# Routing the second batch inside the first chunk's stages

## The chip, the cores and the metric

One core of a Trainium2 chip runs the program. The metric is the device time of one execution in microseconds (us), median of several runs; lower is better. PE is TensorE, DVE VectorE, ACT ScalarE, POOL GpSimd, SP the engine that issues the DMAs here.

## What is computed

```python
x = L0_attn_x                                   # 2 x 1024 x 256, float32
x = x + 0.5 * ffn(layernorm(x))                 # stage "f = 0" of the kernel
x = x + attention(layernorm(x))                 # 16 heads of 128, causal, rope
x = x + 0.5 * ffn(layernorm(x))                 # "f = 1", same weights

def ffn(x):                                     # 8 experts, top 2, rank 16, hidden 704
    gate_logits = einsum('bsd,ed->bse', x, gate_w)
    topw, sel = top_k(gate_logits, 2)
    topw = softmax(topw, axis=1)                # over the 1024 tokens of a batch, for each of the 2 slots
    base_up, base_gate = xt @ w_up.T, xt @ w_gate.T
    for e in range(8):
        c = sum(where(sf == e, wf, 0), axis=1)
        h_e = silu(base_up + 2 * (xt @ up_A[e].T @ up_B[e].T)) * (base_gate + 2 * (xt @ gate_A[e].T @ gate_B[e].T))
        mixed_h += c * h_e
        lora_down += 2 * (c * h_e @ down_A[e].T @ down_B[e].T)
    return mixed_h @ w_down.T + lora_down
```

The softmax of the router runs along the tokens, so that a batch's weights need a maximum and a sum over all of its 1024 tokens, and these lie in all 128 partitions. The two batches need nothing of each other.

## The kernel before

The 2048 tokens are four chunks of 512 (chunks 0 and 1 are batch 0, chunks 2 and 3 batch 1). Every float32 matmul is made of three in rounded form: a number is split into a high part (`..._h`, a copy by ACT) and a low part (`..._l`, a subtraction by `low`, line 314, on POOL or DVE), and `product` (lines 1278 to 1280) multiplies high by high, low by high and high by low. The names below are followed by what they stand for in the profile: `xn` the normed tokens, `xnT_h/l` the same turned, `w_h/l` the feed-forward weights (a small block 0 with router and low-rank weights, then blocks 1 to 6, one for each stage), `um_h/l` the low-rank products times the expert mask, `hid_h/l` and `mixed_h/l` what a stage hands to the down products.

Each feed-forward part has an **opening** and four chunks of six **stages** (m = 0 to 5). The opening norms and turns the chunks (L1291), makes the router's logits (L1304 ends each group), turns them (L1314), and DVE runs the routing chain in `router` (L923 to L958: top two, index, maximum, shift, sum, mask `cm`). Twice the chain goes to POOL for a reduction over the partitions (`partition_all_reduce`, L524 for the maximum, L527 for the sum; `part` in, `whole` out), and once to ACT for the exponent. Then `cm_pad` is turned (L1352), spread over the ranks (L1358 to L1362, kept by ACT in `spread`) and multiplied with the low-rank products into four `um` tiles, whose low parts POOL makes. Only then can PE run the four low-rank products of stage 0 and, after them, start stage 1.

In a stage, PE makes for each of two experts slots up and gate sums; ACT applies silu, DVE multiplies (`hid`), ACT and POOL split `hid` (two `hid_l`) and `mixed` (one `mixed_l`), and PE uses them one stage later: in stage m + 1 it runs `down_a(m, 0)`, `down_a(m, 1)` (waits on `hid_low`) and `down(m)` (waits on `mixed_low`). POOL has besides these, in the first chunk, the low parts of the weight blocks (`w_l`), and in stages 3 and 4 two `um_l` each for the next chunk. Each engine works its queue strictly in the order in which the code lists it; there is no planner. PE's order is in `slot_a`, `slot_b` and `ffn_chunk`.

The second opening follows attention. The last head pair is followed by `DRAIN_STEPS` = 9 steps (t = 32 to 40) which finish the last tiles, and the norms of chunks 0 to 2 and the first weight blocks are worked in there by step numbers (`STATS_AT`, `NORM_AT`, `TURN_AT`, `DRAIN_SPLIT_AT`).

## Time and profile before

| | |
|---|---|
| median of 3 runs | 1500.9 us (1499.84 to 1502.98) |
| profiled execution: its own time | 1501.39 us |
| its span, first to last instruction | 1499.6 us |
| PE busy | 95% of the span |
| DVE, ACT, POOL busy | 71%, 60%, 52% |
| mean granted TensorE clock | 0.985 of full speed |

Busy shares are means over the whole span. A granted clock of 1.00 is 2.4 GHz, 0.5 is 1.2 GHz; a value between is a mean over a stretch that had both.

### The profile page before, as it was taken

Reading aid. Unit: us, or ns where it says so; the run is one execution under the profiler, and the core shown is the slowest. Engines: PE = TensorE matmul, PEld = TensorE weight load, DVE = VectorE, ACT = ScalarE, POOL = GpSimd, SP = SyncE. Lnnn points to the kernel's source line nnn. Section 1 sums busy time; section 2 is a strip of 40 time slices with the busy share of each in tenths; the row PEclk is TensorE's granted clock in tenths of the full one; section 3 lists DMA queues with packets and bytes.
Section 4 is the critical chain, followed back from the end, with each engine's and each line's share of the span. In section 5 each row is a group of like instructions: output and inputs, shape, how many; then the busy total and the mean of one; then the engine's idle time right before and its main releaser. Section 6 shows DMA issues by size and latency. Waiting matters only on the chain.

```text
span 1499.6 us, 25599 instructions
## 1 busy us (share of the span) xinstructions
PE 1420.6 (95%) x8912; PEld 1265.2 (84%) x8912; DVE 1058.1 (71%) x2368; ACT 906.9 (60%) x1881; POOL 786.6 (52%) x701
## 2 busy tenths in 40 slices
PE   5899999699999999999999999999999987899998
PEld 4688888588999899999989998999899975788886
DVE  7567776877767776777677777776776776575665
ACT  3534443577767767777677667776776653444433
POOL 4555444355555555565555555555555543655443
PEclk9899999899999999999999999999999999999999
DMA  4000001000000000000000000000000030000000
GB/s 165 1 1 1 1 1 50 22 8 16 8 8 8 15 8 8 15 8 8 15 1 8 23 1 8 22 1 8 8 1 2 1 110 1 0 15 1 15 15 15
DMA packets 11422, 23.40 MB, mean 16 GB/s; under 512 B 928, under 2 KB 5024, under 8 KB 11168
## 3 DMA queue, kind: packets, MB, share of 16 engines
q1 hardware_dynamic: 11296, 21.78, 4.4%
q8 instruction: 72, 1.18, 0.3%
q14 instruction: 54, 0.44, 0.1%
HBM read 19.68 MB, written 2.10 MB: 15 GB/s over the span
## 4 chain that ended last, share of the span: by engine, by line
PE 84%; DVE 11%; issue 3%; ACT 1%; POOL 1%; DMA 0%; DVEq 0%; ACTq 0%; POOLq 0%
PE ps L1278 24%; PE ps L1280 24%; PE ps L1279 24%; PE ps L1619 9%; DVE ps L1217 2%; DVE pT_l L314 1%; DVE mixed L1020 1%; DVE hid L1010 1%; PE ps L1291 1%; DVE stats L870 1%; DVE hid L997 0%; DVE spread L889 0%; POOL um_l L314 0%; DVE xn L889 0%; DVE part_sum L1036 0%
## 5 line engine op out<-in xcount | busy, mean ns | idle before, releaser
L597 POOL TENSOR_SCALAR probs<-probs,inv_sum 128x128 f32<-128x128 f32 (+7 forms) x256 | 213.2, 833 | 383.0 <-DVE inv_sum L1173 382.9
L1217 DVE CUSTOM_DVE_ANT_0 ps<-ps,causal 128x128 f32<-128x128 f32 (+7 forms) x256 | 195.0, 762 | 210.9 <-PE ps L1280 209.2
L825 ACT ACTIVATE probs<-ps,neg_max 128x128 f32<-128x128 f32 (+7 forms) x256 | 189.1, 739 | 79.3 <-DVE neg_max L1217 79.3
L314 POOL TENSOR_TENSOR hid_l<-hid,hid_h 128x512 fp32r<-128x512 f32 x80 | 107.5, 1344 | 182.8 <-ACT hid_h L680 182.8
L314 DVE TENSOR_TENSOR pT_l<-ps,pT_h 128x512 fp32r<-128x512 f32 (+3 forms) x384 | 200.7, 550 | 2.3 <-ACT pT_h L804 1.9
L804 ACT ACTIVATE pT_h<-ps 128x512 fp32r<-128x512 f32 (+3 forms) x384 | 174.3, 490 | 37.2 <-PE ps L1619 34.7
L586 POOL TENSOR_TENSOR rot_sin<-swapped,rope 128x512 f32<-128x512 f32 x128 | 165.4, 1293 | 54.7 <-ACT swapped L781 54.7
L1619 PE MATMUL ps<-ident,probs 128*128 128x128 f32 x1152 | 170.6, 275 | 21.7 <-DVE pT_l L314 19.3
L1280 PE MATMUL ps<-pT_h,v_l 128*128 128x256 f32 (+1 forms) x640 | 179.2, 280 | 0.0
L1279 PE MATMUL ps<-pT_l,v_h 128*128 128x256 f32 (+1 forms) x640 | 179.1, 280 | 0.0
L1278 PE MATMUL ps<-pT_h,v_h 128*128 128x256 f32 (+1 forms) x640 | 178.2, 278 | 0.8 <-DVE oA_l L314 0.8
L314 POOL TENSOR_TENSOR qk<-rot,qk 128x512 fp32r<-128x512 f32 x124 | 159.3, 1285 | 0.0
L1619 PEld LDWEIGHTS ps<-ident,probs 128*128 128x128 f32 x1152 | 128.8, 141 | 33.4 <-issue 28.1
L1278 PE MATMUL ps<-qk,qk 128*128 128x384 f32 (+5 forms) x384 | 150.8, 393 | 0.0
L997 DVE TENSOR_TENSOR hid<-ps,spread 128x512 f32<-128x512 f32 x80 | 55.3, 691 | 109.2 <-PE ps L1280 108.8
L1280 PE MATMUL ps<-qk,qk 128*128 128x384 f32 (+5 forms) x384 | 131.4, 342 | 0.0
L1279 PE MATMUL ps<-qk,qk 128*128 128x384 f32 (+5 forms) x384 | 131.0, 341 | 0.0
L673 ACT ACTIVATE up_act<-ps 128x512 f32<-128x512 f32 (+1 forms) x96 | 56.9, 593 | 117.7 <-PE ps L1280 117.7
L1278 PEld LDWEIGHTS ps<-pT_h,v_h 128*128 128x128 f32 x640 | 121.5, 190 | 6.5 <-DVE pT_l L314 1.4
L1279 PEld LDWEIGHTS ps<-pT_l,v_h 128*128 128x128 f32 x640 | 121.5, 190 | 5.3
L1280 PEld LDWEIGHTS ps<-pT_h,v_l 128*128 128x128 f32 x640 | 121.6, 190 | 0.0
L780 ACT ACTIVATE swapped<-ps 64x512 f32<-64x512 f32 x128 | 76.2, 595 | 63.9 <-DVE rot L1154 61.2
(184 smaller groups left out, 4068.4 us busy)
## 6 DMA issues: line engine op xcount, KB each, us to landing
w_raw<-attn_w SPq DMA_DIRECT2D x32, 256.0 KB, 2.7
w_in<-ffn_w SPq DMA_DIRECT2D x12, 576.0 KB, 8.6
x_sb<-x_in SPq DMA_DIRECT2D x4, 512.0 KB, 5.5
out<-x_sb SPq DMA_DIRECT2D x3, 512.0 KB, 2.9
rope<-rope_w SPq DMA_DIRECT2D x1, 1024.0 KB, 7.9
w_in<-ffn_w SPq DMA_DIRECT2D x2, 264.0 KB, 4.9
expand_raw<-expand_w SPq DMA_DIRECT2D x2, 256.0 KB, 7.8
out<-x_sb SPq DMA_DIRECT2D x2, 256.0 KB, 2.1
```

What stands on the lines that cost most here:

```text
L314: return eng.tensor_tensor(dst, src, high.bitcast(F32), ALU.subtract)
L586: pool.tensor_tensor(rot_sin[:], swapped[:], rope[:, 1, 512 * ch:512 * ch + 512], ALU.mult)\
L597: pool.tensor_scalar(probs[s % 4][:, 0:n], probs[s % 4][:, 0:n], inv_sum[:, s % 4:s % 4 + 1], 1.0, ALU.mult, ALU.mult).then_inc(probs_read ...
L673: act.activation(up_act[0:rows, j], ps[0:rows, bank, :], ACT.Silu).then_inc(silu_done, 1)
L780: act.activation(swapped[0:64], ps[64:128, bank, :], ACT.Copy)
L804: act.activation(pT_h[i // 2 % 2][:, slot:slot + count, half:half + P], ps[:, bank, 0:P * count].rearrange("p (a b) -> p a b", a=count), A ...
L825: act.activation(probs[t % 4][:, 0:a * n].rearrange("p (a n) -> p a n", a=a), view, ACT.Exp, bias=neg_max[:, t % 4:t % 4 + 1], scale=-1.0, ...
L1217: dve.tensor_tensor_reduce(out=view, in0=view, in1=causal[:, SEQ - a * n:].rearrange("p (a n) -> p a n", a=a), scale=-SCALE, scalar=HUGE, ...
L1278: pe.matmul(dst, w[0], x[0], start=start, stop=False, skip_group_check=skip)
L1279: pe.matmul(dst, w[0], x[1], start=False, stop=False, skip_group_check=skip)
L1280: return pe.matmul(dst, w[1], x[0], start=False, stop=stop, skip_group_check=skip)
L1619: ins = pe.transpose(ps[:, bank, P * k:P * k + P], probs[s % 4][:, P * kt:P * kt + P], ident[:])
```

## The change

Each opening now routes batch 0 alone: chunks 0 and 1 are normed, their logits made and their routing chain run; the chain of batch 1 (chunks 2 and 3) is cut into four pieces (`route_pick`, `route_shift`, `route_sum`, `route_weigh`) that DVE runs in stages 1 to 4 of chunk 0. The norm of chunk 3 and the logits of chunks 2 and 3 go into stage 0. Each chain now has ten links instead of a common twelve, each reduction covers one batch (2 columns instead of 4), and there are four reductions in a feed-forward part where there were two. In the first part, input and weight loads alternate; two of the first four `um_l` are made by DVE (`um_first_low`); one weight block fewer is split ahead of stage 0 (`EARLY_SPLITS` 3 for 4) and so one more in the stages. In the second part, norms of chunks 0 and 1, logits, batch 0's chain, low-rank products, the first up and gate sums and the mask are worked into steps 20 to 39 of the last head pair. Buffers are placed anew.

```diff
-EARLY_SPLITS = 4
+EARLY_SPLITS = 3
-ROUTE_CHAIN, ROUTE_MAX, ROUTE_SHIFTED, ROUTE_SUMMED = 12, 6, 7, 8
+ROUTE_CHAIN, ROUTE_INDEX, ROUTE_MAX, ROUTE_SHIFTED, ROUTE_SUMMED = 10, 2, 4, 5, 6
...
+STATS_AT = [20, 21, 23, 25, 35, 37, 39]
+AGGREGATE_AT = [21, 25, 37]
+NORM_AT = [(23, 24), (26, 27), (38, 39)]
+TURN_AT = [(25, 25), (28, 30)]
+SPLIT_AT = [27, 34, 38]
+LOGITS_AT, TURN_LOGITS_AT = 32, 33
+PICK_AT, SHIFT_AT, SUM_AT, WEIGH_AT = 34, 36, 37, 38
+LOW_RANK_AT, BASE_AT, MASK_AT = (35, 36), (37, 38), 39
```

On POOL:

```diff
+            def route_reduce(f, b, k):
+
+                of = slice(2 * b, 2 * b + 2)
+                pool.wait_ge(route_chain, ROUTE_CHAIN * (2 * f + b) + (ROUTE_MAX, ROUTE_SUMMED)[k])
+                pool.partition_all_reduce(whole[:, k, of], part[:, k, of], P,
+                                          (bass.bass_isa.ReduceOp.max, bass.bass_isa.ReduceOp.add)[k])\
                     .then_inc(route_whole, 1)
...
                     hid_low_part(g, m, 1)
                     mixed_low_part(g, m)
+                    if c == 0 and m in (1, 3):
+                        route_reduce(f, 1, m // 2)
...
+                    layer_norm(0, 0)
+                    layer_norm(1, 1)
+                    split_ffn(f, 0)
+                    layer_norm(2, 0)
+                    number_experts()
+                    split_ffn(f, 1)
+                    route_reduce(f, 0, 0)
+                    route_reduce(f, 0, 1)
+                    split_ffn(f, 2)
+                layer_norm(2 * CHUNKS * f + 3, 1)
+                for s in (1, 3):
                     um_low_part(CHUNKS * f, s)
...
+                        if t == PICK_AT + 1:
+                            route_reduce(1, 0, 0)
+                        if t == SUM_AT + 1:
+                            route_reduce(1, 0, 1)
```

On DVE, in `ffn_chunk` and ahead of it:

```diff
+                    if c == 0 and m == 0:
+                        layer_norm_low(2 * CHUNKS * f + 3, 3, LN_BANKS[f][3])
...
+                    if c == 0 and m == 1:
+                        route_pick(f, 1)
+                    if c == 0 and m == 2:
+                        route_shift(f, 1)
+                    if c == 0 and m == 4:
+                        route_weigh(f, 1)
...
+                    if c == 0 and m == 3:
+                        route_sum(f, 1)
...
+            def first_setup(f):
+                g = CHUNKS * f
+                mask_low_part(g, FIRST_MASK_BANK[f])
+                mask_low_rank(g, UM_UP)
+                mask_low_rank(g, UM_UP_STEP)
+                um_first_low(g, UM_UP)
+                mask_low_rank(g, UM_GATE)
+                mask_low_rank(g, UM_GATE_STEP)
+                um_first_low(g, UM_GATE)
```

On PE, in `slot_a` (first piece) and `slot_b`:

```diff
+                if c == 0 and m == 0:
+                    if f == 1:
+                        router_logits(f, 2)
+                    pe.wait_ge(um_raw, 4 * g + 4)
+                    layer_norm(2 * CHUNKS * f + 3, xn_of(3, f), LN_BANKS[f][3])
                 if c < CHUNKS - 1:
                     if m == 1:
+                        if c == 0:
+                            turn_logits(f, 1)
...
+                if c == 0 and m == 0:
+                    router_logits(f, 3)
```

What stands in POOL's queue around the first part's reductions, before (`w_l` weight blocks, `um_l`, `hid_l`, `mixed_l` as above; the rows that say only ISA have no operands and belong to the instruction behind them):

```order
L524 ISA
L524 ISA whole<-part 128x4 [waits route_chain]
L527 ISA whole<-part 128x4 [waits route_chain]
L314 ISA
L314 TENSOR_TENSOR um_l<-part_sum,um_h 128x512 [waits um_high] x4
L314 TENSOR_TENSOR hid_l<-hid,hid_h 128x512 [waits hid_high]
L314 TENSOR_TENSOR w_l<-w_in,w_h 128x1152 [waits w_high]
```

And now the same engine in stages 1 to 3 of the first chunk (L318 is `low`, L548 the reduction):

```order
L318 TENSOR_TENSOR mixed_l<-mixed,mixed_h 128x512 [waits mixed_high]
L548 ISA
L548 ISA whole<-part 128x2 [waits route_chain]
L318 ISA
L318 TENSOR_TENSOR hid_l<-hid,hid_h 128x512 [waits hid_high]
L318 TENSOR_TENSOR w_l<-w_in,w_h 128x1152 [waits w_high]
L318 TENSOR_TENSOR hid_l<-hid,hid_h 128x512 [waits hid_high]
L318 TENSOR_TENSOR mixed_l<-mixed,mixed_h 128x512 [waits mixed_high]
L318 TENSOR_TENSOR hid_l<-hid,hid_h 128x512 [waits hid_high]
L318 TENSOR_TENSOR um_l<-part_sum,um_h 128x512 [waits um_high] x2
L318 TENSOR_TENSOR w_l<-w_in,w_h 128x1152 [waits w_high]
```

The two reductions stood together, between one pair of bare ISA rows, ahead of all stages; a reduction with a pair of its own now stands between `mixed_l` of stage 1 and `hid_l` of stage 2, and another such trio between `mixed_l` of stage 3 and the `um_l` of stage 4.

POOL's queue ahead of the second part, before (the end of attention, `probs` being its tiles, and the second opening):

```order
L314 TENSOR_TENSOR w_l<-w_in,w_h 128x1152 [waits w_high]
L514 TENSOR_TENSOR rstd<-var_eps,minus_half 128x4 [waits ln_var]
L572 IOTA expert_i 128x8 [waits y_added]
L524 ISA
L524 ISA whole<-part 128x4 [waits route_chain]
L527 ISA whole<-part 128x4 [waits route_chain]
L314 ISA
L314 TENSOR_TENSOR um_l<-part_sum,um_h 128x512 [waits um_high] x4
```

And now:

```order
L553 IOTA expert_i 128x8 [waits pv_done]
L318 TENSOR_TENSOR w_l<-w_in,w_h 128x1152 [waits w_high]
L548 ISA
L548 ISA whole<-part 128x2 [waits route_chain]
L536 ISA
L536 TENSOR_TENSOR rstd<-var_eps,minus_half 128x4 [waits ln_var]
L548 ISA
L548 ISA whole<-part 128x2 [waits route_chain]
L318 ISA
L318 TENSOR_TENSOR w_l<-w_in,w_h 128x1152 [waits w_high]
L536 TENSOR_TENSOR rstd<-var_eps,minus_half 128x4 [waits ln_var]
L318 TENSOR_TENSOR um_l<-part_sum,um_h 128x512 [waits um_high] x2
```

The norm's `rstd` of chunk 2 now stands between the two reductions and has a bare ISA row on either side of it; a weight block and a second `rstd` stand between the sum and the first `um_l`.

## Rows read from the trace of the kernel before

**Rows 1.** The page: busy time (part 1) and the chain that ended last (part 4).

```profile
PE 1420.6 (95%) x8912; PEld 1265.2 (84%) x8912; DVE 1058.1 (71%) x2368; ACT 906.9 (60%) x1881; POOL 786.6 (52%) x701
...
PE 84%; DVE 11%; issue 3%; ACT 1%; POOL 1%; DMA 0%; DVEq 0%; ACTq 0%; POOLq 0%
```

**Rows 2.** Busy time by engine, 40 to 60 us; then granted clock, DMA share, GB/s.

```profile
40.00:60.00 20.00, 15.67 (x47) 10.41 (x47) 11.09 (x12) 9.54 (x16) 10.96 (x7) 0.66 0.00 0
```

**Rows 3.** Timeline of POOL, first opening: start, us, instruction, idle before it.

```profile
17.85 2.66 POOL L314 TENSOR_TENSOR w_l<-w_in,w_h 128x1152 fp32r<-128x1152 f32 x1
...
36.61 0.39 POOL L524 PARTITION_ALL_REDUCE whole<-part  x1 [5.53 <-DVE part L932]
38.07 0.52 POOL L527 PARTITION_ALL_REDUCE whole<-part  x1 [1.08 <-DVE part L942]
45.75 2.50 POOL L314 TENSOR_TENSOR um_l<-part_sum,um_h 128x512 fp32r<-128x512 f32 x2 [7.16 <-ACT um_h L655]
```

**Rows 4.** Timeline of POOL, second opening.

```profile
1266.19 0.39 POOL L524 PARTITION_ALL_REDUCE whole<-part  x1 [12.55 <-DVE part L932]
1267.65 0.52 POOL L527 PARTITION_ALL_REDUCE whole<-part  x1 [1.08 <-DVE part L942]
1275.44 2.49 POOL L314 TENSOR_TENSOR um_l<-part_sum,um_h 128x512 fp32r<-128x512 f32 x2 [7.26 <-issue]
```

**Rows 5.** Timeline of ACT: rounding of the first um_h, both openings.

```profile
43.68 1.30 ACT L655 ACTIVATE um_h<-part_sum 128x512 fp32r<-128x512 f32 x2 [0.16 <-DVE part_sum L984]
...
1272.94 1.30 ACT L655 ACTIVATE um_h<-part_sum 128x512 fp32r<-128x512 f32 x2
```

**Rows 6.** Timeline of DVE: first maxima, first mask; late y sum, second mask.

```profile
35.34 0.28 DVE L932 TENSOR_REDUCE part<-top 128x2 f32<-128x16 f32 x2
...
39.74 0.23 DVE L973 COPY cm_pad<-cm 128x128 f32<-128x128 f32 x1
...
1236.87 0.69 DVE L1206 TENSOR_TENSOR x_sb<-ps,x_sb 128x512 f32<-128x512 f32 x1
...
1269.31 0.23 DVE L973 COPY cm_pad<-cm 128x128 f32<-128x128 f32 x1
```

**Rows 7.** Timeline of PE: first low-rank product and start of stage 1, both openings.

```profile
47.15 0.77 PE L1278 MATMUL ps<-um_h,w_h 128*128 128x512 f32 x1 [2.17 <-POOL um_l L314]
...
53.89 0.63 PE L1278 MATMUL ps<-xnT_h,w_h 128*128 128x512 f32 x1
...
1276.84 0.77 PE L1278 MATMUL ps<-um_h,w_h 128*128 128x512 f32 x1 [3.25 <-POOL um_l L314]
...
1283.58 0.41 PE L1278 MATMUL ps<-xnT_h,w_h 128*128 128x512 f32 x1
```

**Rows 8.** Timeline of POOL in the first chunk, stages 1 to 4.

```profile
69.01 1.29 POOL L314 TENSOR_TENSOR mixed_l<-mixed,mixed_h 128x512 fp32r<-128x512 f32 x1
...
74.13 2.72 POOL L314 TENSOR_TENSOR w_l<-w_in,w_h 128x1152 fp32r<-128x1152 f32 x1 [1.10 <-ACT w_h L633]
...
83.21 3.45 POOL L314 TENSOR_TENSOR um_l<-part_sum,um_h 128x512 fp32r<-128x512 f32 x2
...
89.14 2.98 POOL L314 TENSOR_TENSOR um_l<-part_sum,um_h 128x512 fp32r<-128x512 f32 x2
```

**Rows 9.** Timeline of PE in the first chunk: stages 3 and 5.

```profile
79.17 0.40 PE L1278 MATMUL ps<-hid_h,w_h 128*128 128x512 f32 x1
...
97.27 0.39 PE L1278 MATMUL ps<-w_h,mixed_h 128*128 128x256 f32 x1
...
98.79 0.40 PE L1278 MATMUL ps<-um_h,w_h 128*128 128x512 f32 x1
...
100.17 0.39 PE L1278 MATMUL ps<-xnT_h,w_h 128*128 128x512 f32 x1
```

**Rows 10.** Timeline of PE: after an idle stretch, and at full clock.

```profile
1249.80 1.94 PE L1291 MATMUL ps<-ident,xn 128*128 128x128 f32 x8 [5.29 <-DVE xn L889]
...
1257.76 1.04 PE L1291 MATMUL ps<-ident,xn_odd 128*128 128x128 f32 x8
```

More of the change, by code:

```diff
@@ L155, in build @@
             cm = sbuf(st, "cm", [P, TILES, MASK_ROWS])
+            hid_h = sbuf(st, "hid_h", [P, 2, CHUNK], F32R)
+            hid_l = sbuf(st, "hid_l", [P, 2, CHUNK], F32R)
+            hid = sbuf(st, "hid", [P, 2, CHUNK])
+            sbuf(st, "before_values", [P, 48])
             cm_pad = sbuf(st, "cm_pad", [P, CT, P])
+            top_at = sbuf(st, "top_at", [P, TILES, 8], U32)
+            expert_i = sbuf(st, "expert_i", [P, EXPERTS], I32)
+            expert_f = sbuf(st, "expert_f", [P, EXPERTS])
+            part = sbuf(st, "part", [P, 3, 2 * BATCH])
+            whole = sbuf(st, "whole", [P, 2, 2 * BATCH])
+            part_sum = sbuf(st, "part_sum", [P, 2, CHUNK])
+            mixed = sbuf(st, "mixed", [P, CHUNK])
             spread = sbuf(st, "spread", [P, 2, 4, CHUNK])
@@ L1045, in dm_low_part, with um_first_low, first_setup @@
                 low(dve, dm_l[:], part_sum[:, 0], dm_h[:]).then_inc(dm_low, 1)
-            def first_setup(g):
-                pad_mask(g, 0)
-                mask_low_part(g, FIRST_MASK_BANK)
-                for s in range(4):
-                    mask_low_rank(g, s)
+            def um_first_low(g, s):
+                dve.wait_ge(um_high, 4 * g + s + 1)
+                low(dve, um_l[:, g % 2, s], part_sum[:, s % 2], um_h[:, g % 2, s]).then_inc(um_low_first, 1)
+            def first_setup(f):
+                g = CHUNKS * f
[6 more added lines that the diff above has]
+                um_first_low(g, UM_GATE)
             def ffn_chunk(f, c):
@@ new lines, in prepare_ffn @@
+            def prepare_ffn(t):
+                for j, at in enumerate(STATS_AT):
+                    if t == at:
+                        stats_pair(j)
+                for c, at in enumerate(AGGREGATE_AT):
+                    if t == at:
+                        aggregate(2 * CHUNKS + c, c % 2)
+                for c, steps in enumerate(NORM_AT):
+                    for half, at in enumerate(steps):
+                        if t == at:
+                            if c == 0 and half == 0:
+                                dve.wait_ge(proj_ready, UNITS * 4 * PAIRS - 1)
+                            layer_norm(2 * CHUNKS + c, c, c % 2, xn, 0, range(2 * half, 2 * half + 2))
+                for c, steps in enumerate(TURN_AT):
+                    for kt, at in enumerate(steps):
+                        if t == at + 1:
+                            layer_norm_low(2 * CHUNKS + c, c, LN_BANKS[1][c], [kt])
+                if t == PICK_AT - 1:
+                    dve.wait_ge(pv_done, 16 * (PAIRS - 1) + 8)
+                    dve.memset(cm_pad[:], 0.0)
+                if t == PICK_AT:
+                    dve.wait_ge(proj_ready, UNITS * 4 * PAIRS)
+                    route_pick(1, 0)
+                if t == SHIFT_AT:
+                    route_shift(1, 0)
+                if t == SUM_AT:
+                    route_sum(1, 0)
+                if t == WEIGH_AT:
+                    route_weigh(1, 0)
+                    pad_mask(CHUNKS, 0)
@@ L1256, in attention @@
                     if last:
-                        for c in range(EARLY_NORMS):
-                            norm_early(2 * CHUNKS + c, c, t - STEPS)
+                        prepare_ffn(t)
             ffn(0)
@@ L1666, in attention @@
                     else:
+                        if last and t == LOGITS_AT:
+                            pe.wait_ge(exp_done, STEPS * PAIRS - 1)
+                            router_logits(1, 0)
                         if t < STEPS:
@@ L1669, in attention @@
                         side(p, t, first, last)
+                    for c, steps in enumerate(TURN_AT if last else ()):
+                        for kt, at in enumerate(steps):
+                            if t == at:
+                                bank = LN_BANKS[1][c][kt]
+                                bank_free(bank)
+                                layer_norm(2 * CHUNKS + c, xn_of(c, 1), LN_BANKS[1][c], [kt])
+                                bank_user[bank] = "norm", KT * (2 * CHUNKS + c) + kt
                     chunk = chunk_of_step(p, t, PV_LAG, first)
```

453 lines of the change are left out of this document (234 added, 219 removed).

## Prediction

> **What bounds the kernel now.** I read the page first. Its busy times and its chain of work that ended last [rows 1] say that PE is the bound: 95% busy, and 84% of the chain. So the whole time is PE's work plus the stretches in which PE stands still or runs at a low clock. The change removes no matmul to speak of (order of work, not its amount), so only those stretches can move.
>
> The windows show where they are: in the two openings. From 40 to 60 us PE is busy for 15.67 us of 20, and at a mean granted clock of 0.66, that is mostly at the 1.2 GHz level [rows 2]. The timeline of PE gives the marks that I use: in the first opening the first low-rank product starts at 47.15 and stage 1 at 53.89, in the second at 1276.84 and 1283.58 [rows 7]. Both firsts wait for POOL's `um_l`.
>
> Then POOL's own timeline, because both marks point there. Before the first `um_l` POOL idles 7.16 us in one opening and 7.26 in the other, counted from the end of the second reduction [rows 3, 4]. What `um_l` needs, the first of two `um_h` of ACT, which take 1.30 us together, was there after 43.68 + 0.65 = 44.3 and 1272.94 + 0.65 = 1273.6 [rows 5]. POOL started 1.4 and 1.9 us after that. The delay behind its input differs by 0.4, the delay behind the reduction by 0.1: the interval belongs to POOL itself. In the order of instructions a bare ISA row stands just there, between reduction and `um_l`. I read it as POOL exchanging the code that it runs, with a price of **7.2 us on the way out** of the reduction. On the way in another bare row stands ahead of the reduction: in the first opening it starts 5.53 us after POOL's instruction before it and 1.0 us after DVE's maxima, which end at 35.34 + 0.28 = 35.62 [rows 3, 6], while the sum behind it, for which nothing is exchanged, only waited for DVE, 1.08 us in both openings. In the second opening POOL had idled 12.55 us, and no such delay shows [rows 4]. So **5.5 us on the way in**, hidden where POOL has nothing to do. A visit to a reduction costs POOL 5.5 + 0.4 + 7.2 = 13.1 us, during which it can do nothing else.
>
> The Trainium skill states the same kind of price (GPSIMD Engine Reference, 2.1 Instruction dispatch): the first call of a freshly loaded kernel pays an instruction load of about 6 us, which no instruction in the profile shows. As an estimate from that page a visit would be 6 + 0.4 + 6 = 12.4 us and the total below some 5 us lower. The trace agrees in kind; its own intervals are used. The rule speaks against this change.
>
> **The change part by part.** Before there were two visits, one for each feed-forward part, each with both reductions in it. After the change the order shows seven: one in the first opening, two in the second (`rstd` parts its reductions), and two in chunk 0 of each part, behind `mixed_l` of stages 1 and 3.
>
> *Chunk 0.* I follow POOL from the trace of the first part, with stage 1 starting where it does now. PE first gets `turn_logits` of batch 1, 0.7 us by the size of its 8-column transposes (my estimate), and DVE's pieces push stage 1's `mixed_l` about as much: it ends at 69.01 + 1.29 + 0.7 = 71.0 [rows 8].
> - Visit 1: 71.0 + 13.1 = 84.1. Then `hid_l` 1.3 (the size of `mixed_l`): 85.4. PE wants it for `down_a` of stage 3 at 79.17 [rows 9] + 0.7 = 79.9, so PE stalls 5.5 us.
> - Behind it POOL has a weight block of 2.7, `hid_l`, `mixed_l`: 90.7. Stage 3 (POOL): `hid_l` 1.3, two `um_l` 3.45, the weight block that `EARLY_SPLITS` moved here 2.7, `hid_l`, `mixed_l` [rows 8]: 100.7.
> - Visit 2: 113.8. Then two `um_l` 3.0 [rows 8] and two `hid_l` and `mixed_l`, 3.9: 120.7. PE has long come to stage 5 and waits for these three.
> - After the last of them PE has `down` and the last low-rank products: from 97.27 to 100.17 [rows 9], 2.9 us. Chunk 1 starts at 123.6 instead of 100.17: **+23.4 us**.
> The stall ahead of `hid_l` of stage 4 is over 6 us long. After 5.29 us of idle time eight transposes took 1.94 us against 1.04 at full clock, and a 512-column matmul behind a stall 0.77 against 0.40 [rows 7, 9, 10]: the clock had fallen to its lower level and came back after work. I take 1.5 us: +24.9 for each part, **+49.8** for both. Bounds: if POOL is paced as above but PE's other waits overlap better, 20; if every small stall also costs clock, 28.
> What is queued behind the visits: on POOL all of the above; DVE's `route_shift` waits for the first reduction with stage 2's second `hid` behind it, `route_weigh` for the second with stage 4's second `hid` behind it. Both end before POOL gives out the next `hid_l`, so they add nothing. ACT swaps its tables twice more; it has room.
>
> *First opening.* POOL's visit starts behind its weight block of 2.66 us, which ran from 17.85 [rows 3]; with DVE now norming chunk by chunk I put its end at 22.8 (estimate, 2 us for the later norm). In: 28.3, where it was 36.61. The mask is then padded 3.0 to 2.6 us later, as now (39.74 against 36.61 [rows 3, 6], a little less for half the tiles), at 31: 9 us earlier. But what follows on POOL is out at 37.2, weight block 39.9, `rstd` 41, first `um_l` 42; the second `um_l` pair of DVE hangs on it through `part_sum`, so the gate's first product is at 43.7. Then stage 0 has chunk 3's transposes, two more products and the logits of chunk 3, some 7.5 us, at a clock like now: stage 1 at 51.5, against 53.89. **-2 us**, bounds -6 and +3.
>
> *Second opening.* The last steps go by the y sums: that of t = 36 is at 1236.87 [rows 6]. POOL's weight block of step 35 ends near 1238, so the maximum is reduced near 1244. Out 7.2, `rstd` 1, in 5.5, sum 0.5: 1258; mask at 1259, against 1269.31 [rows 6]. Out again 1265.5, weight block 1268, `rstd` 1269, `um_l` 1270.5, gate's product 1272, then stage 0 with the logits of chunk 2 and chunk 3's norm on top, 10.5 us: stage 1 at 1282.5 against 1283.58. **-1 us**, bounds -6 and +6. The work that was pulled ahead of 1244 fills PE's idle time, but the end of the opening hangs on POOL's two visits, not on PE. Cheaper loads, new buffers and `um_first_low` are inside these sums.
>
> Sum against the profiled execution's own time of 1501.4: 1501.4 + 49.8 - 3 = **1548 us**; the median of the runs is 0.5 lower, which changes nothing at this size.
>
> **The rivals.**
> 1. *The exchange costs POOL only what its neighbours show beyond their inputs*: 1.0 us in and 1.4 to 1.9 out, a visit of 3.1. For it: these are the only delays behind an input that the trace has [rows 3 to 6]. Against: 7.16 and 7.26 agree better than 1.4 and 1.9. Then POOL's slack in chunk 0 nearly covers a visit (+3 for each part), and the openings gain 7 and 15: 1501.4 + 6 - 22 = 1485 us, faster. Between 3.1 and 13.1 the total rises by 6.3 us per us of visit, so the change pays only below 5.6 us. Chance 0.08.
> 2. *Only the way out costs*, the 5.53 being DVE's lateness: a visit is 8.6 us. Chunk 0 gives 24.9 - 2 x 4.5 = 16 for each part, the openings gain 14: 1501.4 + 32 - 14 = 1519. Chance 0.12.
> 3. *The second opening gets worse too*: DVE's `route_shift` and `route_weigh` stand in its queue ahead of attention's last sums, and if these hold PE while POOL is also late, the opening ends up to 12 us later: 1562. For it: DVE has the sum of t = 40 and the last norm behind `route_weigh`. Against: the mask comes later still. Chance 0.08.
> 4. *The change does nothing measurable*, gains of the openings equal to the losses: it needs a visit of about 5.6 us, which no interval shows. Chance 0.02.
> The forecast itself has 0.70, with 1532 to 1560 as its own range.
>
> **How the numbers follow.** From 1520 to 1562 the range takes the forecast with its bounds and most of rivals 2 and 3. Faster by over 0.2% (3 us, about what a measurement of this kernel can tell from no change): rival 1, 0.08. Within: 0.02. Slower: the rest, 0.90.
>
> **What the profile after would show.** POOL: about 7 us idle behind every reduction, whoever the next instruction waits for, and 5.5 ahead of one that comes late to POOL; seven visits. In chunk 0, PE waits on `hid_l` for several us in stage 3 and for more than 10 in stage 5, and chunk 1 begins some 70 us after stage 1's start, now 46. Stage 1 begins within 6 us of where it does now in both parts. I would be wrong if the interval behind a reduction shrank to 2 us where the next input is early; then stages 3 and 5 run without stalls, and the openings' gain stands.

## The result, and the profile after

The changed kernel takes 1557.5 us (median of 4 runs, 1556.8 to 1558.5) against 1500.4 us of the kernel before beside it: 3.8% slower, ratio 1.038 with an interval of 1.037 to 1.039. The forecast was 1548 us. The profiled execution took 1558.2 us, its span is 1556.4 us, 56.8 more than before.

The page of the changed kernel (busy time, granted clock in 40 slices, chain that ended last), to be read beside [rows 1]:

```profile
PE 1438.7 (92%) x8912; PEld 1274.4 (82%) x8912; DVE 1075.6 (69%) x2384; ACT 912.6 (59%) x1889; POOL 781.9 (50%) x701
...
PEclk9879999899999999999999999999999996889999
...
PE 78%; DVE 8%; issue 8%; POOL 5%; ACT 1%; DMA 0%; DVEq 0%; POOLq 0%; ACTq 0%
```

PE's share of the time fell from 95 to 92%, its share of the chain from 84 to 78%, and "issue" and POOL rose in it. The clock falls to 0.7 in slice 3, chunk 0 of the first part, to 0.6 in slice 34, the end of the second opening, and to 0.8 in the two behind it, chunk 0 of the second part.

Below, a visit is POOL's way into a reduction, the reduction or reductions, and its way back out to plain operations.

The timeline of POOL in the changed kernel (start, us, instruction, idle before it), chunk 0 of the first part and then the second opening, answers to [rows 3, 4]:

```profile
66.64 1.28 POOL L318 TENSOR_TENSOR mixed_l<-mixed,mixed_h 128x512 fp32r<-128x512 f32 x1
...
73.93 0.37 POOL L548 PARTITION_ALL_REDUCE whole<-part  x1 [6.01 <-issue]
...
81.14 1.25 POOL L318 TENSOR_TENSOR hid_l<-hid,hid_h 128x512 fp32r<-128x512 f32 x1 [6.84 <-issue]
...
96.43 1.29 POOL L318 TENSOR_TENSOR mixed_l<-mixed,mixed_h 128x512 fp32r<-128x512 f32 x1
...
103.51 0.40 POOL L548 PARTITION_ALL_REDUCE whole<-part  x1 [5.79 <-issue]
...
111.57 2.48 POOL L318 TENSOR_TENSOR um_l<-part_sum,um_h 128x512 fp32r<-128x512 f32 x2 [7.66 <-issue]
...
116.47 1.72 POOL L318 TENSOR_TENSOR mixed_l<-mixed,mixed_h 128x512 fp32r<-128x512 f32 x1
...
1266.03 2.70 POOL L318 TENSOR_TENSOR w_l<-w_in,w_h 128x1152 fp32r<-128x1152 f32 x1 [8.63 <-ACT w_h L666]
...
1274.49 0.37 POOL L548 PARTITION_ALL_REDUCE whole<-part  x1 [5.76 <-issue]
...
1282.63 1.05 POOL L536 TENSOR_TENSOR rstd<-var_eps,minus_half 128x4 f32<-128x4 f32 x1 [7.77 <-issue]
...
1289.90 0.41 POOL L548 PARTITION_ALL_REDUCE whole<-part  x1 [6.22 <-issue]
...
1297.76 3.02 POOL L318 TENSOR_TENSOR w_l<-w_in,w_h 128x1152 fp32r<-128x1152 f32 x1 [7.45 <-issue]
```

Behind each visit's last reduction POOL stands 6.8 to 7.8 us, ahead of its first 5.7 to 6.2 us, "issue" in the releaser's place: it waits for nothing the profile knows. 66.64 + 1.28 to 73.93 is such a way in, 73.93 + 0.37 to 81.14 such a way out.

The timeline of PE, with the marks of [rows 7] and the waits between them:

```profile
51.30 0.40 PE L1375 MATMUL ps<-xnT_h,w_h 128*128 128x512 f32 x1
...
82.45 0.50 PE L1375 MATMUL ps<-hid_h,w_h 128*128 128x512 f32 x1 [1.86 <-POOL hid_l L318]
...
105.59 0.76 PE L1375 MATMUL ps<-xnT_h,w_h 128*128 128x512 f32 x1 [4.11 <-DVE hid L1050]
...
115.32 0.79 PE L1375 MATMUL ps<-hid_h,w_h 128*128 128x512 f32 x1 [4.41 <-POOL hid_l L318]
...
122.33 0.39 PE L1375 MATMUL ps<-xnT_h,w_h 128*128 128x512 f32 x1
...
1291.52 1.08 PE L1449 MATMUL ps<-ident,cm_pad 128*128 128x128 f32 x4 [11.63 <-DVE cm_pad L1023]
...
1299.52 0.78 PE L1375 MATMUL ps<-um_h,w_h 128*128 128x512 f32 x1
...
1315.72 0.40 PE L1375 MATMUL ps<-xnT_h,w_h 128*128 128x512 f32 x1
...
1386.12 0.39 PE L1375 MATMUL ps<-xnT_h,w_h 128*128 128x512 f32 x1
```

The first low-rank product of the second part starts at 1299.52, stage 1 at 1315.72, chunk 1 at 1386.12. PE's longest wait is that for the mask, 11.63 us. Two windows show what that does (busy time of PE, PEld, DVE, ACT, POOL, then the granted clock):

```profile
1280.00:1290.00 10.00, 0.00 (x0) 0.00 (x0) 0.74 (x2) 0.00 (x0) 1.15 (x2) 0.74 0.00 0
1290.00:1300.00 10.00, 6.39 (x19) 4.59 (x20) 7.30 (x22) 4.06 (x7) 2.55 (x2) 0.50 0.00 0
```

PE does nothing in the first and works at a granted clock of 0.50, all of it at 1.2 GHz, in the second.

Four marks of PE divide each kernel's span into five stretches. In all tables below "opening" is the start of stage 1 in the first part, "chunk 0" from there to the start of chunk 1, "to opening 2" from there to the start of stage 1 in the second part, "chunk 0'" the same again, "rest" what is left. All in us, from the timelines of the profiled executions:

| kernel | opening | chunk 0 | to opening 2 | chunk 0' | rest | span |
|---|---|---|---|---|---|---|
| before | 53.9 | 46.3 | 1183.4 | 46.3 | 169.8 | 1499.6 |
| after | 51.3 | 71.0 | 1193.4 | 70.4 | 170.3 | 1556.4 |
| difference | -2.6 | +24.8 | +10.0 | +24.1 | +0.5 | +56.8 |
| forecast | -2 | +24.9 | -1 | +24.9 | 0 | +46.8 |

The third term lies outside its bounds. The experiments ask whether the others are right for the reasons given, and what the third consists of.

### The profile page after: what moved, and what is told of

It is laid out like the page before. It is cut to its first block, busy times and chain, and to the rows that moved or that the text cites. A ratio compares the mean times of both kernels' runs of the same rounds, so it can differ in the third digit from the quotient of the medians.

```text
span 1556.4 us, 25665 instructions
## 1 busy us (share of the span) xinstructions
PE 1438.7 (92%) x8912; PEld 1274.4 (82%) x8912; DVE 1075.6 (69%) x2384; ACT 912.6 (59%) x1889; POOL 781.9 (50%) x701
## 4 chain that ended last, share of the span: by engine, by line
PE 78%; DVE 8%; issue 8%; POOL 5%; ACT 1%; DMA 0%; DVEq 0%; POOLq 0%; ACTq 0%
PE ps L1375 23%; PE ps L1377 22%; PE ps L1376 22%; PE ps L1733 8%; DVE ps L1315 2%; DVE pT_l L318 2%; POOL w_l L318 1%; POOL hid_l L318 1%; POOL um_l L318 1%; PE ps L1388 1%; POOL mixed_l L318 0%; POOL rstd L536 0%; DVE hid L1063 0%; DVE stats L926 0%; DVE mixed L1073 0%
## 5 line engine op out<-in xcount | busy, mean ns | idle before, releaser
L318 POOL TENSOR_TENSOR hid_l<-hid,hid_h 128x512 fp32r<-128x512 f32 x80 | 109.9, 1375 | 197.4 <-ACT hid_h L724 183.6
L318 DVE TENSOR_TENSOR pT_l<-ps,pT_h 128x512 fp32r<-128x512 f32 (+3 forms) x384 | 200.6, 549 | 6.2 <-ACT pT_h L851 5.9
L318 POOL TENSOR_TENSOR qk<-rot,qk 128x512 fp32r<-128x512 f32 x124 | 159.3, 1285 | 0.0
L724 ACT ACTIVATE hid_h<-hid 128x512 fp32r<-128x512 f32 (+1 forms) x96 | 60.4, 629 | 100.6 <-DVE hid L1063 100.6
```

Source lines behind the costliest of these rows:

```text
L318: return eng.tensor_tensor(dst, src, high.bitcast(F32), ALU.subtract)
L724: act.activation(hid_h[0:rows, j], hid[0:rows, j], ACT.Copy).then_inc(hid_high, 1)
```

## The experiments

The tables' columns are those above; times in front are medians. In e1 to e4 and e9 some or all reductions over the partitions are plain copies of each partition's own value; the routing weights then use that value.

### e3: the kernel before without its visits

```diff
-                pool.partition_all_reduce(whole[:, 0, :], part[:, 0, :], P, bass.bass_isa.ReduceOp.max)\
-                    .then_inc(route_whole, 1)
+                pool.tensor_copy(whole[:, 0, :], part[:, 0, :]).then_inc(route_whole, 1)
```
(the sum likewise)

> The kernel before with its four reductions as POOL copies (same departure from the reference, both batches). Theory: there the visits were nearly hidden, and only 1.0 us ahead of the first maximum and 1.4 and 1.9 us behind the sums go: 1500.4 - 4.5 = 1496. Rival (exchanging cost more than that, also on POOL's later work): under 1490.

1494.6 us, ratio 0.9973 (0.9961 to 0.9985).

| kernel | opening | chunk 0 | to opening 2 | chunk 0' | rest | span |
|---|---|---|---|---|---|---|
| e3 | 47.5 | 46.3 | 1182.2 | 46.6 | 170.5 | 1492.9 |

That is the theory's 1496 within 1.5 us. The first opening is 6.4 us shorter, the second hardly. The timeline of POOL in e3 shows why for the second; its row answers to the reduction of [rows 4]:

```profile
1260.91 0.19 POOL L524 COPY whole<-part 128x4 f32<-128x4 f32 x1 [12.41 <-DVE part L930]
...
1268.03 2.52 POOL L314 TENSOR_TENSOR um_l<-part_sum,um_h 128x512 fp32r<-128x512 f32 x2 [5.57 <-ACT um_h L653]
```

POOL had idled 12.41 us when the maxima came: the way in had always been hidden here, and of the way out all but the last part lies beside mask and spreads, since `um_l` still waits 5.57 us, now for ACT. By the table a visit of 13.1 us costs 1.25 us (1183.41 - 1182.16) where POOL has nothing to do. From the maxima to stage 1 alone it is 17.8 us against 15.3 (1283.58 - 1265.78 and 1275.88 - 1260.58), 2.5 us for the visit.

In the first opening the same count gives 18.5 against 15.6 us (53.89 - 35.34 and 47.45 - 31.83), 2.9 us for the visit and not 6.4. The other 3.5 us arose ahead of any reduction, where the two kernels are the same: DVE's maxima came at 35.34 in the profiled run of the kernel before [rows 6] and at 31.83 in e3. Where that begins, the timelines of DVE and POOL show, first in the kernel before and then in e3:

```profile
18.98 4.99 DVE L889 TENSOR_SCALAR spread<-x_sb,mean_var,rstd 128x256 f32<-128x256 f32 x4
...
20.88 2.61 POOL L314 TENSOR_TENSOR w_l<-w_in,w_h 128x1152 fp32r<-128x1152 f32 x1 [0.38 <-ACT w_h L633]
```

```profile
19.04 2.65 DVE L887 TENSOR_SCALAR spread<-x_sb,mean_var,rstd 128x256 f32<-128x256 f32 x4
...
21.64 2.65 POOL L314 TENSOR_TENSOR w_l<-w_in,w_h 128x1152 fp32r<-128x1152 f32 x1 [1.07 <-ACT w_h L631]
...
31.83 0.28 DVE L930 TENSOR_REDUCE part<-top 128x2 f32<-128x16 f32 x2
```

DVE's four operations of a norm took 4.99 us where POOL's weight block began in their midst, and 2.65 where it began at their end. Which of the two a run gets was not controlled here.

### e1, e4, e5: chunk 0

e1 makes both reductions of the second batch copies, e4 the sum alone:

```diff
+                if b == 1:                      # e4: if b == 1 and k == 1
+                    pool.tensor_copy(whole[:, k, of], part[:, k, of]).then_inc(route_whole, 1)
+                    return
                 pool.partition_all_reduce(whole[:, k, of], part[:, k, of], P,
```

e5 keeps both, but DVE no longer waits for them:

```diff
-                dve.wait_ge(route_whole, 5 * f + 2 * b + 2)
-                link(dve.tensor_tensor(route[:, of_batch(b), :], ..., spread_over(whole[:, 0, :], b), ALU.subtract) ...
+                if b == 0:
+                    dve.wait_ge(route_whole, 5 * f + 2)
+                shift = (whole, part)[b]
+                link(dve.tensor_tensor(route[:, of_batch(b), :], ..., spread_over(shift[:, 0, :], b), ALU.subtract) ...
```
(and the same ahead of `reciprocal`; the second batch's weights then use each partition's own values)

> The changed kernel, with batch 1's two reductions in chunk 0 of each part replaced by plain POOL copies of part to whole (each partition's own maximum and sum: the routing weights of batch 1 are not the reference's). Theory (POOL pays 5.5 to 6 us ahead of a reduction and 7 behind it): four visits fall away, chunk 0 from stage 1 to chunk 1 goes from 71.0 and 70.4 us to about 47, total 1557.5 - 47 = 1510 us. Rival (what moved into the stages costs by its own work: DVE's routing pieces, the weight block, the logits and the norm of chunk 3): chunk 0 stays over 60 us, total over 1535.

> The changed kernel with the second batch's maximum still reduced over the partitions in chunk 0's stage 1, and the sum in stage 3 taken by a plain copy on POOL (that batch's routing weights then use each partition's own sum). Theory: the two visits of a part are about equal and add up, 19.4 us of a part for both in the first pair of runs, so one costs 9.7 us a part: chunk 0 takes about 61 us and the kernel 1537 us. Rival: POOL has some slack in chunk 0 that the first visit uses up, so that one alone is much cheaper than half, 3 to 6 us a part: chunk 0 takes 55 to 58 us and the kernel 1524 to 1530 us. A third way: the first visit is dearer than the second, since it meets the four products' low parts in stages 1 and 2: 63 us or more, 1541 us or more.

> The changed kernel with all reductions in place, but DVE shifts and weighs batch 1 by each partition's own maximum and sum (part instead of whole), so that it never waits for POOL's two reductions in chunk 0; POOL's queue is untouched. Theory (POOL itself is what is missing, its own hid_l and mixed_l are late): within 2 us of 1557.5; the stalls of PE behind DVE's hid in stages 3 and 5 (2.0 and 4.1 us) vanish and the ones behind POOL's hid_l grow by as much. Rival (DVE's queue, blocked behind route_shift and route_weigh, is what costs): 12 us or more faster, 1545 or less.

Measured: e1 1517.9 us (ratio 1.0126), e4 1533.2 us (1.0217), e5 1556.5 us (1.0385, 1.0368 to 1.0403).

| kernel | opening | chunk 0 | to opening 2 | chunk 0' | rest | span |
|---|---|---|---|---|---|---|
| e1, no visit | 51.7 | 51.6 | 1191.4 | 51.6 | 169.9 | 1516.2 |
| e4, first visit | 51.6 | 59.0 | 1190.4 | 60.3 | 169.5 | 1530.8 |
| e5, DVE free | 50.7 | 71.1 | 1192.7 | 70.1 | 170.1 | 1554.7 |
| after, both | 51.3 | 71.0 | 1193.4 | 70.4 | 170.3 | 1556.4 |

The visits cost 19.4 and 18.8 us a part. They are neither equal nor is one hidden: the first alone costs 7.4 and 8.7, the second on top of it 12.0 and 10.1, of the 13.2 to 13.9 us of POOL that each takes. e4 lies between its theory (1537) and its rival (1524 to 1530): POOL's slack pays for some 5 us of the first visit and for 2 to 4 of the second.

e5 settles who is missed. The timeline of PE in it:

```profile
82.32 0.80 PE L1379 MATMUL ps<-hid_h,w_h 128*128 128x512 f32 x1 [5.87 <-POOL hid_l L318]
...
115.33 0.80 PE L1379 MATMUL ps<-hid_h,w_h 128*128 128x512 f32 x1 [12.72 <-POOL hid_l L318]
```

The waits on DVE's `hid` are gone (4.11 at 105.59 in the changed kernel), and chunk 0 takes the same time: the stall has moved to POOL's `hid_l`, 5.87 us in stage 3 and 12.72 in stage 5. DVE's own wait for the reductions is covered. So is PE's pace: over chunk 0 PE is busy 56.25 us at a mean granted clock of 0.83 in the changed kernel and 50.59 at 0.86 in e5, and both take 71 us.

e1 missed its 1510: without any visit chunk 0 is still 5.3 us longer than before.

### e9: the 5.3 us that are no visit

The timelines of DVE and PE in e1, stage 4:

```profile
90.03 0.17 DVE L1007 RECIPROCAL part<-whole 128x2 f32<-128x2 f32 x1 [1.31 <-POOL whole L549]
...
90.23 1.04 DVE L1008 TENSOR_TENSOR route<-route,part 128x16 f32<-128x16 f32 x1
...
91.31 2.46 DVE L1011 TENSOR_TENSOR cm<-cm,route 128x64 f32<-128x64 f32 x2
...
93.81 0.69 DVE L1053 TENSOR_TENSOR hid<-ps,spread 128x512 f32<-128x512 f32 x1
```

```profile
94.65 0.47 PE L1378 MATMUL ps<-xnT_h,w_h 128*128 128x512 f32 x1 [3.03 <-DVE hid L1053]
```

Ahead of stage 4's second `hid` DVE waits 1.31 us for POOL's copy and then spends 3.8 us on the weighing, since two operations on 64 columns take 2.46 us beside POOL's `um_l` and `hid_l`, and one on 16 columns 1.04; in the second opening of the changed kernel, with POOL idle, they took 0.36 and 0.17. PE waits 3.03 us. e9 is e1 with that piece moved:

```diff
-                    if c == 0 and m == 4:
-                        route_weigh(f, 1)
...
                     mix(g, m)
+                    if c == 0 and m == 4:
+                        route_weigh(f, 1)
```

> The kernel of e1 (both reductions of the second batch as plain copies on POOL) with the weighing of the second batch's routes moved in DVE's order from the middle of chunk 0's stage 4 to behind that stage's last operation. Theory: the 5.3 us by which a part's chunk 0 is longer in e1 than in the kernel before, with no visit left in it, are mainly PE's stall of 3.03 us on DVE's hid in stage 4 and the lower clock behind it, and DVE is late there because the weighing waits for POOL's copy and its operations are stretched beside POOL's um_l. Without it there chunk 0 takes 47 to 48.5 us and the kernel 1510 to 1512 us. Rival: DVE has no room for these operations anywhere in chunk 0, and they hold stage 5 or chunk 1 as long: 51 us, 1517 to 1518 us.

1511.1 us, ratio 1.0074 (1.0057 to 1.0091): chunk 0 takes 48.4 us in both parts, 3.2 less than in e1, as the theory had it. The remaining 2.1 are not taken apart; `turn_logits` with 0.7 us of PE is among them.

### e2: the whole new order without visits

e1's edit for both batches.

> The changed kernel with all eight reductions as POOL copies (no partition sees another's maximum or sum). Theory: as the run with copies in chunk 0 alone, and the first opening 7 us shorter, the second 15 (its mask then waits for PE's own pulled-ahead work, not for POOL): about 1488. Rival for the second opening (the 10 us lost there come from PE work that stands ahead of the top-two search, which a copy does not shorten): the last attention tile is turned at the same distance from chunk 1 of the first part as with reductions, and the gain there is under 10 us.

1499.8 us, ratio 1.0002 (0.9993 to 1.0012). The theory's 1488 is missed by 12 us: 8 are those by which e1, its base, had missed already, 3 lie in the first opening (3.6 gained for 7), and under 1 in the second (14.4 for 15).

| kernel | opening | chunk 0 | to opening 2 | chunk 0' | rest | span |
|---|---|---|---|---|---|---|
| e2 | 47.7 | 50.5 | 1177.0 | 51.6 | 169.8 | 1496.7 |
| e3, old order | 47.5 | 46.3 | 1182.2 | 46.6 | 170.5 | 1492.9 |

Between these two stands the new order alone: 0.3 in the first opening, +4.3 and +5.0 in chunk 0, and -5.1 on the way to the second part's stage 1. Against the changed kernel, e2 shows the visits' price there: 1193.39 - 1177.03 = 16.36 us. Before, it was 1.25. Split in this way the third term is 16.36 - 1.25 - 5.13 = +9.98 (the parts must add up, as each is a difference of two of the same four rows): the pulled-ahead work did pay, by 5 us, and the visits came out of hiding.

### e8, e6, e10: the second opening

e8 takes both reductions in one visit, by asking for chunk 2's `rstd` only behind them:

```diff
-NORM_AT = [(23, 24), (26, 27), (38, 39)]
+NORM_AT = [(23, 24), (26, 27), (39, 40)]
...
-                        for c, at in enumerate(AGGREGATE_AT):
+                        for c, at in enumerate((21, 25, 39)):     # POOL's rstd
```

> The changed kernel with the reciprocal deviation of chunk 2 of the second part taken after both reductions of that opening instead of between them, and its normalization one step later. Theory: one visit of POOL holds both reductions, so a way out of 7.8 us and a way in of 6.2 us leave the chain, less the exponent and the sum on DVE and ACT that lie between them anyway (about 1 us): the mask comes about 12 us earlier, near 1279 us, and the kernel takes about 1545 us. Rival: PE's own work that was pulled ahead ends at 1281 us in the changed kernel, so no more than 10 us can be won: 1547 to 1549 us; and a chunk 2 that is late for its place after the opening would give some back, 1550 us.

1547.6 us, ratio 1.0324 (1.0306 to 1.0341): the rival's figure, by another cause. The timelines of POOL, DVE and PE in e8:

```profile
1273.08 0.37 POOL L548 PARTITION_ALL_REDUCE whole<-part  x1 [5.97 <-issue]
...
1275.64 0.42 POOL L548 PARTITION_ALL_REDUCE whole<-part  x1 [2.19 <-DVE part L993]
...
1283.11 1.05 POOL L536 TENSOR_TENSOR rstd<-var_eps,minus_half 128x4 f32<-128x4 f32 x1 [7.05 <-issue]
```

```profile
1284.20 2.71 DVE L945 TENSOR_SCALAR xn<-x_sb,mean_var,rstd 128x256 f32<-128x256 f32 x1 [5.94 <-POOL rstd L536]
```

```profile
1290.47 0.79 PE L1455 MATMUL ps<-maskT_h,expand 128*128 128x512 f32 x1 [10.31 <-DVE maskT_l L318]
```

The reductions are 2.19 us apart and PE turns the mask 13.1 us earlier (counted, as all such shifts here, from the start of chunk 1). But the way out is still there, `rstd` stands behind it, DVE's norm waits 5.94 us for `rstd`, and PE waits 10.31 for the `maskT_l` behind the norm. Stage 1 gains 10.4 us. Not PE's own work held it, as the rival had said, but the way out again.

e6 asks what made the first reduction late. The PE work that now stands ahead of the pick is shortened: 12 of the 16 router matmuls of the second part's first two chunks are left out.

```diff
+                    if short:                      # f == 1 and c < 2
+                        ins = pe.matmul(ps[:, bank, :], w_route(w_h, kt), xnT_h[:, kt, chunk_cols(c)],
+                                        start=kt == 0, stop=(kt == KT - 1))
+                        continue
                     product(ps[:, bank, :], (w_route(w_h, kt), w_route(w_l, kt)), xnT(kt, chunk_cols(c)), kt == 0, False)
```

> The changed kernel with the router logits of chunks 0 and 1 of the second part computed with one product for each half of the model dimension in place of four (12 matmuls fewer at attention's step 32; the logits of those tokens are then less exact). Theory: the second opening is late because PE work that was pulled ahead stands in front of the pick of the two largest, so 12 matmuls of 0.27 to 0.43 us fewer bring pick, first reduction, mask and stage 1 of the second part forward by 3 to 5 us: 1553 us. Rival: POOL's visits or DVE's queue set that time whatever the logits do: the mask stays at 1291 to 1292 us and the kernel at 1557 us.

1553.3 us, ratio 1.0356 (1.0341 to 1.0372), the theory's figure. The table does not bear it out: "to opening 2" is 3.6 us shorter, and the changed kernel with e1, e4 and e5, which touch nothing there, spread over 3.0. Here is the stretch itself, from PE's last scores to its last turned tile, first in the changed kernel and then in e6:

```profile
1251.08 0.40 PE L1377 MATMUL ps<-qk,qk 128*128 128x512 f32 x1
...
1263.17 1.03 PE L1733 MATMUL ps<-ident,probs 128*128 128x128 f32 x8
```

```profile
1252.91 0.39 PE L1377 MATMUL ps<-qk,qk 128*128 128x512 f32 x1
...
1260.62 1.04 PE L1738 MATMUL ps<-ident,probs 128*128 128x128 f32 x8
```

12.1 us against 7.7, 4.4 less. Of these only 2.8 are the matmuls left out: e1, e4, e8 and e10, with all sixteen, take 10.5 us, and in the changed kernel the first eight ran at the 1.2 GHz level (0.63 us each, 0.39 in e10). Nor does the gain show at the reduction. From the start of the first part's chunk 1 to it e6 takes 1150.9 us, and so do e4 and e8 (1151.0 and 1150.9), whose edits lie elsewhere; the changed kernel takes 1152.2. For e6 had come 3.0 us later to the last scores, ahead of its edit (mean granted clock 0.88 from 1225 to 1253 us, in the changed kernel 1.00 from 1225 to 1251). So the right figure is in part luck, and e6 shows only what the logits take of PE's time. POOL's rows of e6:

```profile
1263.48 2.69 POOL L318 TENSOR_TENSOR w_l<-w_in,w_h 128x1152 fp32r<-128x1152 f32 x1 [4.28 <-ACT w_h L666]
...
1271.99 0.37 POOL L548 PARTITION_ALL_REDUCE whole<-part  x1 [5.82 <-issue]
```

The weight block starts 2.86 us behind the last turned tile in both kernels (1263.48 - 1260.62, 1266.03 - 1263.17), and the reduction runs 5.82 us behind the block's end. That gave the next theory: the reduction does not wait for the pick at all, but for this block, whose `w_h` ACT makes behind attention's steps. e10 moves the block alone:

```diff
-SPLIT_AT = [27, 34, 38]
+SPLIT_AT = [27, 32, 38]
```

> The changed kernel with one weight block of the second opening rounded on ACT (and so split on POOL) two of attention's steps earlier. In the changed kernel POOL's first reduction there ran at 1274.49, 5.76 us behind this block, which ended at 1268.73; DVE's maxima were ready at 1269.04. Theory: the term of the prediction that failed is the time of this block (it waits for ACT, and ACT for PE's work that was pulled ahead), not the price of a visit; with the block out of the way POOL's way in is hidden up to the maxima: the reduction runs at 1269 to 1270, mask and stage 1 of the second part come some 5 us earlier, and the kernel takes 1551 to 1553 us. Rival: the block delays ACT's and DVE's attention work by as much, or POOL's way in begins only when the maxima are there: the reduction stays at 1273 or later and the kernel at 1556 to 1558 us.

1550.8 us, ratio 1.0339 (1.0322 to 1.0357), just under the theory's 1551 to 1553 and 6.7 us less than the changed kernel for one number in a table. POOL's rows:

```profile
1259.14 2.70 POOL L318 TENSOR_TENSOR w_l<-w_in,w_h 128x1152 fp32r<-128x1152 f32 x1 [0.84 <-ACT w_h L666]
...
1261.80 0.13 POOL L553 IOTA expert_i<- 128x8 int32 x1
...
1268.15 0.37 POOL L548 PARTITION_ALL_REDUCE whole<-part  x1 [6.22 <-DVE part L983]
```

POOL comes to the reduction at 1261.80 + 0.13 and runs it 6.22 us later, 0.6 us behind DVE's maxima. The way in therefore begins when POOL reaches the instruction, not when its data are there, and is hidden up to the maxima, as in [rows 4]. Behind the last turned tile (1262.61) the reduction comes 5.5 us later, in the changed kernel 11.3. "To opening 2" is 1186.8, 6.6 less.

### f1, f2: no reduction on POOL at all

Both shift the exponents by a constant, for which softmax is the same, and sum over the partitions by a matmul with a matrix of ones. They hold while each largest logit of a batch lies between about -20 and 150; before and after need no such bound. f1 does it in the kernel before:

```diff
+                pool.memset(mixed[:, 0:P], 1.0)
+                pool.memset(whole[:, 0, :], 64.0).then_inc(route_whole, 1)
...
-                link(dve.reciprocal(part[:, 2, :], whole[:, 1, :]))
+                link(dve.reciprocal(part[:, 2, :], ps[:, D2, 0:2 * BATCH]))
...
+                pe.wait_ge(route_chain, ROUTE_CHAIN * f + ROUTE_SUMMED)
+                pe.matmul(ps[:, D2, 0:2 * BATCH], mixed[:, 0:P], part[:, 1, :], start=True, stop=True)\
+                    .then_inc(route_whole, 1)
                 turn_mask(first, FIRST_MASK_BANK)
```

f2 in the changed kernel, with e9's late weighing and a matrix `ones` of its own:

```diff
+            def sum_parts(f, b):
+                pe.wait_ge(route_chain, ROUTE_CHAIN * (2 * f + b) + ROUTE_SUMMED)
+                pe.matmul(ps[:, (D2, S1)[b], 0:2], ones[:], part[:, 1, 2 * b:2 * b + 2], start=True, stop=True)\
+                    .then_inc(route_whole, 1)
```
(called ahead of `turn_mask` in both openings and in `slot_a` of stage 4)

> The kernel before, without any reduction on POOL: the exponents are shifted by the constant 64 instead of by the largest logit (softmax is the same for any shift; it holds while the largest logit of a batch lies between about -20 and 150), and the sum over the partitions is a matmul of a 128x128 matrix of ones with the 128x4 partial sums into a free PSUM bank. It should do what the copies did in the kernel before (1494.6 us), less what the matmul adds to the chain in each opening, some 0.5 to 1 us: 1495 to 1497 us, 0.2 to 0.4% faster than the kernel before. Rival: PE reaches the sum's matmul late or the matmul in full precision is slow, and nothing is won: 1500 us.

> The changed kernel's order without any reduction on POOL, and exact: the exponents are shifted by the constant 64 and the sums over the partitions are matmuls of a matrix of ones on PE, four of them, and the second batch's routes are weighed behind stage 4's last operation as in e9. Theory: the copies alone in this order gave 1499.8 us; the late weighing gives back 3 to 3.5 us in each part, and four small matmuls cost up to 1 us each: 1494 to 1497 us, 0.2 to 0.4% faster than the kernel before. Rival: the sums' matmuls wait for DVE in PE's order and stall it: 1500 us or more.

f1: 1498.9 us, ratio 0.9985 (0.9973 to 0.9996). Its 12 runs fall into two groups, 1494.1 to 1495.3 (4) and 1498.9 to 1499.5 (8); the profiled one is of the lower group, so the table says little of the median. Its maxima come at 31.85, as in e3; whether the upper group is made of openings like that of the kernel before (35.34) is not shown. Expected were 1495 to 1497: missed by 2 us. f2: 1496.0 us, ratio 0.997 (0.9961 to 0.9979), as expected: 0.3% faster than the kernel before, 61.5 us faster than the changed one, and the one version that beats both clearly.

| kernel | opening | chunk 0 | to opening 2 | chunk 0' | rest | span |
|---|---|---|---|---|---|---|
| f1 | 48.5 | 46.3 | 1182.2 | 46.3 | 169.3 | 1492.5 |
| f2 | 48.7 | 48.3 | 1179.1 | 48.3 | 169.6 | 1494.0 |

## Why the prediction was right, and where it was not

**The price of a visit: right.** 5.5 in, 0.4, 7.2 out were read from two visits [rows 3, 4]; the changed kernel has 5.7 to 6.2 and 6.8 to 7.8 in every one of seven. Rivals 1 and 2 needed 1 us or nothing on the way in, rival 1 also under 2 on the way out; no row shows either.

**Chunk 0: right, in total and in its steps.** With the first opening 2.6 us earlier, the working gives 81.5 us for the start of `hid_l` behind visit 1, 98.1 for the end of stage 3's `mixed_l`, 118.1 for the last `mixed_l` and 122.5 for chunk 1. The trace has 81.14, 97.7, 118.2 and 122.33. The term for the clock measured 1.2 us for 1.5: from the last `mixed_l` to chunk 1 it is 4.1 us, at full clock it was 2.9. One sign failed: the wait on `hid_l` of more than 10 us in stage 5 is 4.41 in the changed kernel, and 4.11 stand ahead of it at DVE's `hid`, to which the working gave nothing. In e5, where DVE does not wait, both stalls stand as forecast, 5.87 for 5.5 and 12.72 for "more than 10". What the working hid is that 24.8 is not the visits' price: 19.4 is. The other 5.3 is the moved work, 3.2 of it one piece of DVE's in the wrong place, and it would be there with free reductions. Rival 1 gave it nothing and is off for that too: with free visits the change comes out at no gain (e2).

**First opening: right in number, in part by luck.** -2.6 for -2. But 3.5 us of the old opening are the late maxima of that one profiled run. The order alone gives +0.3 there (e2 against e3) and the visits 3.6 now and 2.9 then, so against an opening like that of e3 or f1 the change would lose about 1 us (an estimate from these three).

**Second opening: the step that failed** is "POOL's weight block of step 35 ends near 1238, so the maximum is reduced near 1244", and with it "the work that was pulled ahead of 1244 fills PE's idle time". With the 22.2 us by which chunk 1 starts later, the block should have ended at 1260.2 and the reduction run at 1266.2. They did at 1268.73 and 1274.49, over 8 us later. The date of step 35 came from the y sum of step 36 in the old order [rows 6], but PE's logits now stand between attention's last turns, and with PE all of ACT's steps move, the block's `w_h` among them. These sixteen matmuls take 5.3 us of PE there (1254.33 to 1257.72 and 1259.80 to 1261.73 in the changed kernel). With the block out of the way (e10) the reduction follows the last tile 5.8 us sooner and then stands on the maxima. The rest of the 8.3 us is not taken apart. From the reduction on the chain ran nearly as worked out, with 1.6 us more up to the mask, 1.3 of it the two ways, and 1.1 behind it: mask 9.9 late, stage 1 11.0 late. The mask's row on DVE in the changed kernel:

```profile
1291.14 0.23 DVE L1023 COPY cm_pad<-cm 128x128 f32<-128x128 f32 x1
```

That makes -1 into +10, outside the bounds of -6 and +6 that I gave it.

The old opening's visit cost little there, 1.25 us by the table (e3), near the 1.9 us that the prediction saw behind the input. The new order wins 5.1 us there and pays 15.1 more for visits.

**Rival 3** had the right sign and size (up to 12 us later) and another mechanism, DVE's queue. For the opening that mechanism was not tried by itself; in chunk 0 it is nothing (e5). By medians the 57.1 us divide so: the order alone is +5.2 us (1499.8 - 1494.6, e2 and e3), and the visits cost 57.7 (1557.5 - 1499.8) instead of 5.8 (1500.4 - 1494.6). That these add up proves nothing, since the sum is the same four medians again. The small ones are uncertain by some us, as e3's times run from 1493.4 to 1499.2; by the profiled spans the order alone is +3.8.

## What to carry to other kernels

A switch of POOL between its plain operations and a reduction over partitions costs this kernel 13 to 14 us of POOL each time, so count the switches and not the reductions, and put them where POOL is idle: one visit cost 1.25 to 2.5 us where POOL was idle, 3.6 and 2.9 in the first opening (after, before), 7.4 to 12.0 in chunk 0. A visit that is moved into a stretch in which another engine lives from POOL's output is paid for the most part. When work is pulled ahead, date the steps behind it anew, for every engine that follows the pulled one: the late block here was on a third engine. And before a few us are put down to a cause, compare the stretch ahead of it, which the experiment cannot reach: here 3.5 of 6.4 us lay there.

## What the runs showed of the hardware that was not expected

- **The switch shows no transfer.** I read the bare rows as POOL exchanging its code, and the Trainium skill (GPSIMD Engine Reference, 2.1 Instruction dispatch) has code brought in by DMA for a first call. In the changed kernel no DMA packet at all shows from 96 to 112 us, which holds a whole visit of stage 3, both ways (the trace's DMA view of that stretch):

```profile
DMA packets 0, 0.00 MB, mean 0 GB/s; under 512 B 0, under 2 KB 0, under 8 KB 0
```

 The two instruction queues moved 72 and 55 packets over the whole span; e2, without a reduction, 72 and 55 too. What POOL does in the 6 to 8 us stays open. The 5.7 to 6.2 us of the way in are near the 6 that the page gives for a first call, but here they are paid at each switch, and 6.8 to 7.8 on the way back as well.
- **The way in begins early.** POOL starts it on reaching the reduction, with its data still missing (e10: 6.22 us after the `iota`, 0.6 after the maxima).
- **Small DVE operations beside POOL's.** `expert_f`, 8 columns, took 1.14 us while POOL's weight block ran and 0.17 in e10 with POOL idle; the pair of weighings of 64 columns 2.46 beside `um_l` and `hid_l` and 0.36 without. They end where POOL's instruction ends: the cast at 1268.76 where the block ends at 1268.73, the weighings at 93.77 where `hid_l` ends at 93.69. The same page of the Trainium skill, in 1. Specifications, has POOL share its SBUF interfaces with VectorE, with contention for DVE instructions in a two-port mode or with two SBUF inputs; the weighings have two and agree, and of the cast's mode no row speaks. The rows of DVE, changed kernel and e10:

```profile
1267.62 1.14 DVE L981 CAST expert_f<-expert_i 128x8 f32<-128x8 int32 x1
```

```profile
1267.05 0.17 DVE L981 CAST expert_f<-expert_i 128x8 f32<-128x8 int32 x1
```
